# Gate and up projections by Strassen's seven products per 2x2x2 block, in fp16

**Trace summary.** How to read it: one execution, slowest core, us unless ns; L and a number is a source line. 1 busy time by engine, 2 the same in 40 slices (tenths; PEclk the granted TensorE clock), 3 DMA queues, 4 the chain that set the end, 5 groups by cost and what they waited for, 6 DMA issues and landing times.

```text
span 3443.7 us, 40018 instructions; the slowest of 8 cores (3367.0 to 3443.7 us)
## 1 busy us (share of the span) xinstructions
PE 3216.7 (93%) x14656; PEld 1436.6 (42%) x14656; DVE 1311.1 (38%) x1504; ACT 804.6 (23%) x904; POOL 205.2 (6%) x364
## 2 busy tenths in 40 slices
PE   6998999999999957999999999969999999999997
PEld 2443443444444422444444444434444444444443
DVE  1665665666666643342111121022232221121334
ACT  0554554555555541111000000000010000000001
POOL 1000000000000000000100100000000001000000
PEclk9999999999999988999999999989999999999998
DMA  9333333333233154996555655996556655433555
GB/s 159 47 52 50 64 53 50 55 52 54 51 51 47 27 98 129 253 240 126 78 80 76 98 76 80 93 127 127 110 135 147 147 103 106 74 62 57 103 111 158
DMA packets 189534, 327.50 MB, mean 95 GB/s; under 512 B 97952, under 2 KB 114336, under 8 KB 183072
## 3 DMA queue, kind: packets, MB, share of 16 engines
q0 software_dynamic: 51840, 188.77, 34.4%
q1 hardware_dynamic: 137504, 136.17, 18.3%
HBM read 429.47 MB, written 58.85 MB: 142 GB/s over the span
## 4 chain that ended last, share of the span: by engine, by line
PE 75%; DMA 13%; SPq 4%; DVE 3%; issue 3%; ACT 1%; POOL 0%; DVEq 0%; ACTq 0%; another core or an unknown queue 0%; POOLq 0%
PE PS L565 18%; PE PS L571 18%; PE PS L578 14%; PE PS L455 11%; DMA AB<-rl_sp 8%; PE PS L544 6%; PE PS L522 4%; PE PS L480 4%; SPq L351 4%; DMA rl_sp<-AB 3%; DMA AB<-xT 1%; DMA AB<-AB 1%; ACT AB L620 1%; DVE AB L727 1%; DVE AB L738 1%
## 5 line engine op out<-in xcount | busy, mean ns | idle before, releaser
L455 PE MATMUL PS<-AB 128*128 128x512 bf16 x2944 | 722.8, 383 | 1.5 <-DVE AB L685 1.5
L620 ACT ACTIVATE AB<-PS 128x1024 bf16<-128x1024 f32 x512 | 524.2, 1025 | 574.3 <-PE PS L480 556.5
L578 PE MATMUL PS<-AB 128*128 128x512 bf16 x2816 | 615.8, 382 | 40.2 <-DVE AB L768 37.4
L565 PE MATMUL PS<-AB 128*128 128x512 bf16 x2816 | 623.8, 380 | 2.5 <-DVE AB L764 2.5
L571 PE MATMUL PS<-AB 128*128 128x512 bf16 x2816 | 622.1, 379 | 0.0
L738 DVE TENSOR_TENSOR AB<-AB 128x1024 f32<-128x1024 f32 x384 | 469.8, 1223 | 302.8 <-ACT AB L620 298.4
L795 DVE SCALAR_TENSOR_TENSOR AB<-PS,AB 128x1024 bf16<-128x1024 f32 x88 | 113.0, 1284 | 963.4 <-PE PS L571 963.4
L455 PEld LDWEIGHTS PS<-AB 128*128 128x128 bf16 x2944 | 290.0, 99 | 355.7 <-issue 13.3
L578 PEld LDWEIGHTS PS<-AB 128*128 128x128 bf16 x2816 | 276.6, 98 | 379.1 <-issue 52.3
L669 ACT ACTIVATE AB<-PS,AB 128x1024 f32<-128x1024 f32 x88 | 98.2, 1116 | 1433.8 <-PE PS L565 1433.8
L522 PE MATMUL PS<-AB 128*128 128x512 bf16 x1024 | 312.8, 388 | 120.6 <-DVE AB L727 111.4
(11 more groups left out here) (60 smaller groups left out, 995.4 us busy)
## 6 DMA issues: line engine op xcount, KB each, us to landing
AB<-wg_c POOLq DMA_DIRECT2D x88, 512.0 KB, 5.8
AB<-wu_c POOLq DMA_DIRECT2D x88, 512.0 KB, 8.9
AB<-wd_c POOLq DMA_DIRECT2D x88, 512.0 KB, 6.0
AB<-rl_sp SPq DMA_DIRECT2D x64, 256.0 KB, 5.6
AB<-x SPq DMA_DIRECT2D x16, 1024.0 KB, 9.3
x1f<-AB SPq DMA_DIRECT2D x16, 1024.0 KB, 9.8
AB<-x1f SPq DMA_DIRECT2D x64, 256.0 KB, 6.0
AB<-wv_c POOLq DMA_DIRECT2D x16, 512.0 KB, 5.2
```

The costliest lines, as they stand in the source:

```text
L455: mm = t.matmul(bank(6 + G % 2)[:, 0:512], W[wi % NW][:, di * 128:(di + 1) * 128], XT[:, di * 2048 + c * 512:di * 2048 + (c + 1) * 512], s ...
L565: mm = t.matmul(bank(par * 4 + c)[:, 0:512], GW[i % 3][:, di * 128:(di + 1) * 128], X1T[:, di * 1024 + c * 512:di * 1024 + (c + 1) * 512], ...
L578: return t.matmul(bank(tt)[:, 0:512], HT[:, h2 * 1024 + tt * 128:h2 * 1024 + (tt + 1) * 128], WD[gi % 4][:, (h2 % 4) * 512:(h2 % 4 + 1) * ...
L620: sc.activation(P[u % NP], bank(2 * (u % 2), 2)[:, 0:1024], AF.Exp, bias=-C_SHIFT, scale=ASCL).then_inc(act_exp, 1)
```

**Starting point.**

| what | value |
|---|---|
| median of 3 runs | 3465.93 us (3456.18 to 3984.61) |
| profiled execution, span of the slowest core (core 1; no other time of it was recorded) | 3443.7 us |
| spans of the 8 cores | 3367.0 to 3443.7 us |
| TensorE matmul busy | 3216.7 us (93%) |
| VectorE busy | 1311.1 us (38%) |
| ScalarE busy | 804.6 us (23%) |
| gate and up, first half (1551 to 2159 us): TensorE busy, granted clock, VectorE busy | 608.00 us, 1.00, 115.05 us |
| down, first half (2159 to 2503 us): TensorE busy of 344 us, granted clock | 309.24 us, 0.96 |
| gate and up, second half (2503 to 3110 us): TensorE busy, granted clock, VectorE busy | 606.46 us, 1.00, 136.02 us |

**Task.**

```python
x = layernorm(x + attention(x))                      # 16 heads of 128
def qlinear(x, wq, scale):
    return x @ ((wq - 128.0) * scale[:, None]).T
gate = silu(qlinear(x, wq_gate, s_gate))             # 2048 -> 5632
up   = qlinear(x, wq_up, s_up)                       # 2048 -> 5632
x = layernorm(x + qlinear(gate * up, wq_down, s_down))   # 5632 -> 2048
```

**Patch.** Two tiles of gate (or up), two halves of the features and two halves of the 1024 tokens form a 2x2x2 block. Each half of the tokens' features is stored in fp16, and so are the weights. A block is computed as seven products P1 to P7 of 8 matmuls each, on sums of weight quarters and of token quarters, in place of eight. Several products add into the same PSUM bank one after the other; between them ScalarE copies the bank's value so far, and VectorE adds such copies to other banks to form the four results. Gate uses banks 0 to 2 and up banks 3 to 5. VectorE forms the weight sums for every pair of tiles and the token sums once per half. The transposes of the second half are issued from ScalarE's queue, one every two groups of down matmuls. The SBUF layout, the load and store waits and the order of a few output tiles are adapted. Of the old feed-forward lines only the moved transposes are shown as removed.

```diff
+NQ = 22
+ORDER = ("P1", "P2", "P6", "P5", "P7", "P4", "P3")
...
+    XQ = X1T.rearrange("p (d c t) -> p d c t", d=NDI, c=2)
...
+                if 9 <= tt <= 12:
+                    for di in range(4 * (tt - 9), 4 * (tt - 9) + 4):
                         s_.dma_start_transpose(X1T[:, di * 1024:(di + 1) * 1024],
+                                               x1h[0:1024, di * 128:(di + 1) * 128]).then_inc(x1t_ld[di], 16)
...
-            s_.wait_ge(pe_gu, 2 * NHT)
-            for di in range(NDI):
-                s_.dma_start_transpose(X1T[:, di * 1024:(di + 1) * 1024],
-                                       x1b[1024:2048, di * 128:(di + 1) * 128]).then_inc(x1t_ld[di], 16)
...
+            def gu_load(th, j, tile):
+                r = (j + th) % 2
+                g.dma_start(out=RAW[r][0][tile], in_=wg_h[2 * j + tile]).then_inc(gu_ld[r][tile], 16)
+                g.dma_start(out=RAW[r][1][tile], in_=wu_h[2 * j + tile]).then_inc(gu_ld[r][tile], 16)
...
+                for j in range(NQ):
+                    i = th * NQ + j
+                    if j + 2 < NQ:
+                        g.wait_ge(pe_gu, done(i, "P2", 1))
+                        g.wait_ge(dve_ws, 8 * i + 8)
+                        gu_load(th, j + 2, 0)
+                        g.wait_ge(pe_gu, done(i, "P4", 1))
+                        gu_load(th, j + 2, 1)
...
+            def product(i, name, side):
+                th, j = divmod(i, NQ)
+                raw = RAW[(j + th) % 2][side]
+                w = {"P1": raw[0][:, 0:1024], "P2": raw[0][:, 1024:2048], "P7": raw[1][:, 0:1024],
+                     "P4": raw[1][:, 1024:2048], "P5": S1[th][side], "P6": S2[th][side], "P3": S4[side]}[name]
+                b = 3 * side + {"P1": 0, "P6": 0, "P7": 0, "P4": 0, "P2": 1, "P5": 2, "P3": 2}[name]
+                for k in range(8):
+                    if j == 0 and side == 0 and name in ("P1", "P2"):
+                        t.wait_ge(x1t_ld[k + (8 if name == "P2" else 0)], 16 * (th + 1))
+                    x = {"P1": XQ[:, k, 0, :], "P2": XQ[:, 8 + k, 0, :], "P3": XQ[:, 8 + k, 1, :],
+                         "P7": XQ[:, k, 1, :], "P4": T4[:, k * 512:(k + 1) * 512],
+                         "P5": T1[:, k * 512:(k + 1) * 512], "P6": T2[:, k * 512:(k + 1) * 512]}[name]
+                    mm = t.matmul(bank(b)[:, 0:512], w[:, k * 128:(k + 1) * 128], x,
+                                  start=(name in ("P1", "P2", "P5") and k == 0),
+                                  stop=(k == 7),
+                                  skip_group_check=(name in ("P6", "P7", "P4", "P3")))
+                mm.then_inc(pe_gu, 1)
+
             for th in range(2):
+                for j in range(NQ):
+                    i = th * NQ + j
+                    for side in range(2):
+                        t.wait_ge(dve_dq, 2 * i + side + 1)
+                        if i == 0:
+                            t.wait_ge(dve_ra, 15)
+                        elif j == 0:
+                            t.wait_ge(dve_de, 25 + side)
+                        elif side == 0:
+                            t.wait_ge(act_sil, 4 * i - 1)
+                        else:
+                            t.wait_ge(dve_ht, 4 * i - 1)
+                        product(i, "P1", side)
+                    for side in range(2):
+                        if i == 0:
+                            t.wait_ge(dve_ra, 15 + side)
+                        elif j == 0:
+                            t.wait_ge(dve_de, 27 + side)
+                        else:
+                            t.wait_ge(dve_c, 6 * (i - 1) + 1 + side)
+                        product(i, "P2", side)
+                    for side in range(2):
+                        t.wait_ge(act_cp, 6 * i + 1 + side)
+                        t.wait_ge(dve_ws, 8 * i + 2 + 3 * side)
+                        if j == 0:
+                            t.wait_ge(dve_t, 4 * th + 2)
+                        product(i, "P6", side)
+                    for side in range(2):
+                        if i > 0 and j == 0:
+                            t.wait_ge(dve_de, 29 + side)
+                        elif i > 0:
+                            t.wait_ge(dve_c, 6 * (i - 1) + 5 + side)
+                        product(i, "P5", side)
+                    for side in range(2):
+                        t.wait_ge(act_cp, 6 * i + 3 + side)
+                        t.wait_ge(dve_ws, 8 * i + 3 + 3 * side)
+                        if j == 0:
+                            t.wait_ge(dve_t, 4 * th + 3)
+                        product(i, "P7", side)
+                    for side in range(2):
+                        t.wait_ge(act_cp, 6 * i + 5 + side)
+                        if j == 0:
+                            t.wait_ge(dve_t, 4 * th + 4)
+                        product(i, "P4", side)
+                    for side in range(2):
+                        t.wait_ge(dve_c, 6 * i + 3 + side)
+                        t.wait_ge(dve_ws, 8 * i + 7 + side)
+                        product(i, "P3", side)
...
+                    for side in range(2):
+                        sc.wait_ge(pe_gu, done(i, "P1", side))
+                        if j >= 1:
+                            sc.wait_ge(dve_ht, 4 * (i - 1) + 1)
...
+                        sc.copy(U1[th][side], bank(3 * side)[:, 0:512]).then_inc(act_cp, 1)
+                    if i == 0:
+                        x1_norm(NT - 1)
+                    sc.wait_ge(dve_c, 6 * i + 1)
+                    silu(U1[th][0], U1[th][0], 2 * j)
+                    for side in range(2):
+                        sc.wait_ge(pe_gu, done(i, "P6", side))
+                        if j >= 1:
+                            sc.wait_ge(dve_ht, 4 * (i - 1) + 4)
...
+                        sc.copy(U2[th][side], bank(3 * side)[:, 0:512]).then_inc(act_cp, 1)
+                    for side in range(2):
+                        sc.wait_ge(pe_gu, done(i, "P7", side))
+                        if j >= 1:
+                            sc.wait_ge(dve_ht, 4 * (i - 1) + 2)
...
+                        sc.copy(U3[th][side], bank(3 * side)[:, 0:512]).then_inc(act_cp, 1)
+                    sc.wait_ge(dve_c, 6 * i + 3)
+                    silu(U3[th][0], U3[th][0], 2 * j + 1)
+                    sc.wait_ge(pe_gu, done(i, "P4", 0))
+                    if j >= 1:
+                        sc.wait_ge(dve_ht, 4 * (i - 1) + 3)
+                    silu(G21[th], bank(0)[:, 0:512], 2 * j + 1)
+                    sc.wait_ge(dve_c, 6 * i + 5)
+                    silu(U2[th][0], U2[th][0], 2 * j)
...
+                if th == 0:
+                    for di in range(NDI):
+                        sc.wait_ge(pe_wd, 2 * di + 1)
+                        sc.dma_start_transpose(X1T[:, di * 1024:(di + 1) * 1024],
+                                               x1h[1024:2048, di * 128:(di + 1) * 128]).then_inc(x1t_ld[di], 16)
...
+                for side in range(2):
+                    v.tensor_scalar(RAW2[r][side], RAW2[r][side], -128.0, None, AL.add).then_inc(dve_dq, 1)
+
+            def weight_sums(i, side):
+                th, j = divmod(i, NQ)
+                r = (j + th) % 2
+                a11, a21 = RAW[r][side][0][:, 0:1024], RAW[r][side][1][:, 0:1024]
+                a22 = RAW[r][side][1][:, 1024:2048]
+                v.wait_ge(dve_dq, 2 * i + side + 1)
+                if j >= 1:
+                    v.wait_ge(pe_gu, done(i - 1, "P5", side))
...
+                v.tensor_tensor(S1[th][side], a21, a22, AL.add).then_inc(dve_ws, 1)
+                v.wait_ge(dve_ws, 8 * i + 1 + 3 * side)
+                v.tensor_tensor(S2[th][side], S1[th][side], a11, AL.subtract).then_inc(dve_ws, 1)
+                v.tensor_tensor(a21, a11, a21, AL.subtract).then_inc(dve_ws, 1)
+
+            def weight_s4(i):
+                th, j = divmod(i, NQ)
+                v.wait_ge(dve_ws, 8 * i + 6)
+                for side in range(2):
+                    if j >= 1:
+                        v.wait_ge(pe_gu, done(i - 1, "P3", side))
+                    v.tensor_tensor(S4[side], RAW[(j + th) % 2][side][0][:, 1024:2048], S2[th][side],
+                                    AL.subtract).then_inc(dve_ws, 1)
+
+            def x_sums(th, part):
+                b11, b12, b21, b22 = XQ[:, 0:8, 0, :], XQ[:, 0:8, 1, :], XQ[:, 8:16, 0, :], XQ[:, 8:16, 1, :]
+                t1, t2, t4 = (a.rearrange("p (d t) -> p d t", d=8) for a in (T1, T2, T4))
+                if part == 0:
+                    for di in range(NDI):
+                        v.wait_ge(x1t_ld[di], 16 * (th + 1))
+                else:
+                    v.wait_ge(dve_t, 4 * th + part)
+                if part == 0:
+                    op = v.tensor_tensor(t1, b12, b11, AL.subtract)
+                elif part == 1:
+                    op = v.tensor_tensor(t2, b22, t1, AL.subtract)
+                elif part == 2:
+                    op = v.tensor_tensor(b12, b22, b12, AL.subtract)
+                else:
```

(243 more changed lines are left out.)

212 lines of the change are left out of this document (107 added, 105 removed).

**After the run.** Run time went down by 4.0%.

| what | before | after |
|---|---|---|
| median | 3461.69 us (4 runs, 3456.18 to 3984.61) | 3342.28 us (4 runs, 3300.92 to 3638.18) |
| ratio, after to before | | 0.9596, 95% interval 0.9499 to 0.9693 |
| profiled execution: time; span of its slowest core | no other time; 3443.7 us (core 1) | 3308.58 us; 3307.0 us (core 4) |
| TensorE matmul busy | 3216.7 us | 3077.6 us |
| VectorE busy | 1311.1 us | 1717.7 us |

The kernel became faster. In single executions a lower clock on one die disturbs the time; two of the four after the change (3375.99 and 3638.18 us) were such and are not in the ratio, and the other two took 3308.58 and 3300.92 us.

A forecast was written before the change was run, and what follows sets the result against it. The prediction took TensorE to set the pace where the change acts. From 3466 us it took 152 us for matmuls and 37 us for transposes and added 29 us of waits: 3306 us, range 3262 to 3380.

The forecast's parts named there:

- 152 us: Gate and up: seven products instead of eight cut matmuls from 5632 to 4928, 0.216 us each, saving 152 us.
- fp16 costs no pace: Gate and up: the 152 us saving holds if fp16 matmuls keep the pace of 216 ns each.
- the work on sums is hidden: Gate and up, per pair of tiles: VectorE work of about 14.5 us stays under TensorE's 24.2 us.
- tightest loop: From P7's end through VectorE work to that side's next P1: 7.3 us of work, five products of 8.6 us hide it.
- The rival in which VectorE forms fp16 sums at the float32 rate: Gate and up: sums take 1223 ns, TensorE waits 3.5 us per pair, time near 3460 us; within 2% had 0.11.
- the transposes hold SyncE's queue: Turn to second half: sixteen transposes delay residual loads, VectorE and down weights; nearly all of TensorE's 37.4 us idle returns.
- the starts of the halves: Gate and up: 15 us allowed at the first half's start for transposes before sums, 5 us at the second.
- small waits in between: Gate and up: 9 us allowed for small waits over the 44 pairs of tiles.
- the allowances for waits of 29 us: Gate and up: 9 us over the pairs, 15 us at the first half's start, 5 us at the second.

**Why the time fell, and where the prediction was right and wrong.**

**Main cause: 704 fewer matmuls on an engine that works without a gap in gate and up.** Seven products per block leave 4928 of 5632 matmuls in gate and up. TensorE ran both kinds at 0.216 us each, so 704 x 0.216 = 152 us go. With the eighth product put back into the changed kernel, and nothing else undone, the time was again that of the kernel before: ratio to it 1.0029, interval 0.9977 to 1.008, where the change itself has 0.9596, interval 0.9499 to 0.9693. On the slowest cores gate and up fell from 607.8 to 535.4 us in the first half and from 609.5 to 551.2 us in the second, 130.7 us in all; the missing 21 us are the waits told below.

**Right: fp16 costs no pace, and the work on sums is hidden.** The prediction said VectorE would need about 14.5 us a pair of tiles against 24.2 us of TensorE, and that its tightest loop would just fit. VectorE was busy 14.3 us a pair, and between 1600 and 2085 us and between 2470 and 2972 us TensorE had not one wait. The rival in which VectorE forms fp16 sums at the float32 rate, 1.22 us per 1024 columns, did not come: they took 0.68 to 0.69 us. The prediction's 0.6 us was too low, and its 1.4 us for a dequant too high (1.22 us); the two errors cancel in part. The Trainium skill, in "VectorE: DVE Perf Modes", section "The perf-mode tier table (the rule you actually need)", gives tensor_tensor on bf16 operands in SBUF twice the rate of float32 ones. That table does not list fp16; here fp16 took 0.68 to 0.69 us where float32 takes 1.22 us, so it is nearly twice as fast too.

**Wrong: the step "the transposes hold SyncE's queue, residual loads queue behind them, so spreading them on another queue brings 37 us back".** The first half's down stage went from 344.2 to 330.4 us on the slowest cores, but these are two different cores; by medians over the cores it went from 325.4 to 334.5 us, and core by core it grew on seven of the eight, by 3.8 to 27.6 us. With that move made alone in the kernel before, the time stayed where it was (ratio 0.9977, interval 0.993 to 1.0024), and TensorE's one long wait became many short ones. With the second half's transposes left out of the changed kernel, the down stage took 303.7 to 303.9 us on all eight cores and had no wait. So the transposes do cost this stage some 31 us by median, but by their transfers, not by the queue they stand in: with them a down weight load lands in 12.2 us by median instead of 5.7, the longest on the chain of waits in 29.7 us, and TensorE uses up a weight tile in 6.9 us. Spread over the stage, they slow loads all through it. The Trainium skill, in "DMA: Bandwidth & Descriptors", section "Issuing engines are not separate DMA queues", says that DMAs started by ScalarE, SyncE or GpSimd run on the same 16 engines and interleave. The trace agrees: the transposes on ScalarE's queue took 23.0% of the 16 engines' time, and the loads on the two other queues landed later. The 37.4 us were also read from the slowest core alone, whose stage of 344.2 us was the longest of the eight, and only 30.1 us of them lay in this stage; on the other seven cores the waits for down weights came to 0 to 17.9 us. Open is why the transposes cost one core nothing and another some 40 us: with the move made alone, one core of the eight had no wait for weights, and there the transposes landed in 7.3 us, where the slowest core had 24.9.

**Mis-sized: the starts of the halves.** The prediction allowed 15 us at the first, 5 us at the second and 9 us for small waits in between. Measured on the slowest core were 3.3, 16.9 and none. At the first start TensorE hardly waits for the transposes and sums. At the second, VectorE has eight residual adds of the last down pass ahead of its first sums, the ring of four residual buffers makes the last four wait for loads, and ScalarE's copies after P6, and so P7 and what follows, wait for VectorE. The timeline of VectorE after the change, 2428 to 2452 us (start us, us, engine line op, idle before), shows it:

```profile
2429.07 0.26 DVE L1041 BATCH_NORM_AGGREGATE AB<-AB 128x2 f32<-128x24 f32 x1
2439.95 0.69 DVE L1033 TENSOR_TENSOR AB<-AB 128x512 f32<-128x512 f32 x1 [10.62 <-DMA AB<-x1f]
...
2448.59 0.26 DVE L1041 BATCH_NORM_AGGREGATE AB<-AB 128x2 f32<-128x24 f32 x1
2448.78 1.22 DVE L955 TENSOR_TENSOR AB<-AB 128x1024 f16<-128x1024 f16 x2
2449.92 1.28 DVE L1013 TENSOR_TENSOR AB<-PS,AB 128x512 f32<-128x512 f32 x2
```

VectorE stands idle 10.62 us for one load, and only after all eight adds come the weight sum (L955) and the PSUM sums (L1013) on which the second half's first pair waits. With the second half's transposes left out the same wait was 14.8 us on the slowest core, so it is another matter than the crowded weight loads.

**Why the number was still close.** The predicted 3306 us lies beside the 3308.58 and 3300.92 us, and the median of 3342.28 us is inside the range. The 152 us were right. Of the 37 us from the transposes the profiled slowest cores show 13.8, and that only because they are two different cores. Against that, the allowances for waits of 29 us were above the 22.7 us that gate and up took over 4928 x 0.2159 us (535.4 + 551.2 - 1063.9). The closeness is in part luck. The prediction takes 160 us off a median of 3466 us; the two profiled executions differ by 136.7 us, because the one before took 3443.7 us, 22 us less than that median, and the ratio of 0.9596 is worth 140 us, with 106 to 173 us in its interval. The spread between executions and cores is as large as these errors: in the two profiles the start of gate and up varies from 1493.4 to 1555.5 us over the cores.

**What to carry to other kernels.**

Where one engine works without a gap and another has idle time, trading the first one's instructions for sums on the second can be paid almost in full, if the sums' longest loop fits the time that the products leave; here 130.7 of 152 us came back, and the rest was lost at the two starts. Moving the transposes to another queue brought nothing here: before counting a wait as regained, ask whether the wait is for the issue or for the DMA engines, and look at how long the neighbours' loads take to land. Take a stage's loss from all cores, not from the slowest one.

**What was not expected of the hardware.**

After its 16.9 us wait TensorE came back at half its clock for 4.6 us. The windows around the start of the second half in the changed kernel (us, busy us and count of PE, PEld, DVE, ACT, POOL, granted clock, DMA share, GB/s):

```profile
2435.00:2452.00 17.00, 0.30 (x2) 0.00 (x0) 9.16 (x17) 1.31 (x3) 1.07 (x2) 0.64 0.81 205
2452.20:2456.80 4.60, 4.56 (x11) 1.61 (x12) 0.29 (x2) 0.76 (x2) 0.00 (x0) 0.50 0.85 168
2456.80:2475.00 18.20, 18.20 (x85) 8.23 (x84) 13.84 (x20) 5.09 (x8) 2.13 (x4) 1.00 0.81 192
```

The granted clock fell in the wait, stood at 0.50 (the 1.2 GHz level) for the next 11 matmuls and then at 1.00 (2.4 GHz). With it the 16.9 us wait cost 551.2 - 2464 x 0.2159 = 19 us. Nor was it foreseen that 16 transposes of 4.20 MB in all would hold the DMA engines for nearly a quarter of a 345 us stage.
